# Loading the first context pair in two transfers around the key matrix, and making its first parts before the matrix's

### What does this kernel compute?

```python
# block 1 attention; q is layernorm(x), k = v = context c
kh = einsum('bcn,oc->bon', c, Wk)          # 8 heads of 64: key logits (512 x 512 per batch)
kh = softmax(kh, axis=-1)
context = einsum('bhdn,bhen->bhde', kh, vh)
...
# whole computation
x = x + tanh(g_xattn[0]) * block0_attention(layernorm(x), c)
x = x + tanh(g_ffn[0])   * block0_ffn(layernorm(x))
x = x + tanh(g_xattn[1]) * block1_attention(layernorm(x), c)
x = x + tanh(g_ffn[1])   * block1_ffn(layernorm(x))
```

### Which lines change?

The first pair's rows of the context were one load of 128 partitions, issued second. Now they are two loads of 64 partitions each: batch 0's is issued first, then the key matrix, then batch 1's. The load of the second pair, formerly `c1`, is now called `c2`; each later load is one issue further back. In VectorE's list `cl0` goes ahead of `kw`, and in ScalarE's `ch0` goes ahead of `kw`; nothing else is reordered. GpSimd's and TensorE's lists stay as they are.

```diff
 VECTOR
-kw cl0 kl00 kl01 kl10 id kt00 kl11 sx0 sx1 mx ...
+cl0 kw kl00 kl01 kl10 id kt00 kl11 sx0 sx1 mx ...
 SCALAR
-kw ch0 ch1 ch3 ch2 kl00 kl01 kl10 cw kl11 ...
+ch0 kw ch1 ch3 ch2 kl00 kl01 kl10 cw kl11 ...
 block.sync
+            load("c0", c[half(0), 0], t["c"][half(0), :])
             load("k1", k1[:], t["k1"])
-            load("c0", c[:, 0], rows_of("c", 0))
+            load("c1", c[half(1), 0], t["c"][half(1), :])
             load("const", const[:], t["const"])
-            load("c1", c[:, 1], rows_of("c", 1))
+            load("c2", c[:, 1], rows_of("c", 1))
             load("part", part[:], t["part"])
 block.scalar
                 if k == "ch":
-                    act.wait_ge(loaded[f"c{n[0] // 2}"], 16)
+                    act.wait_ge(loaded[f"c{min(n[0], 2)}"], 16)
```

More of the change, by code:

```diff
@@ L58 @@
 VECTOR = """
-kw cl0 kl00 kl01 kl10 id kt00 kl11 sx0 sx1 mx n00 n01 bi kl20 xt0 xt1 kl21 kl30 k qm km sm00 sm01 sm10 mt0 sm11 sm20
+cl0 kw kl00 kl01 kl10 id kt00 kl11 sx0 sx1 mx n00 n01 bi kl20 xt0 xt1 kl21 kl30 k qm km sm00 sm01 sm10 mt0 sm11 sm20
 sm21 sm30 sm31 mt1 lf0 lf1 mt2 br w0 mt3 wt0 w2 wt1 wt2 wt3 at0 kl31 at1 o0 n10 o1 ft0 g0 n11 f0 ft1 n20 xl0 f1 ql00
@@ L64 @@
 SCALAR = """
-kw ch0 ch1 ch3 ch2 kl00 kl01 kl10 cw kl11 kt01 kt10 kt11 th wq xt0 kl20 kc0 xt1 wk kl21 q0 q1 kl30 vw kt20 qm km v1 v0
+ch0 kw ch1 ch3 ch2 kl00 kl01 kl10 cw kl11 kt01 kt10 kt11 th wq xt0 kl20 kc0 xt1 wk kl21 q0 q1 kl30 vw kt20 qm km v1 v0
 ow lu vm1 vm0 vo ss00 ss01 ss10 ss11 ss20 ss21 w1 ss30 ss31 qw w3 fw at0 at1 kl31 ft0 ft1 kt21 kt30 xh0 xh1 kt31 qs00
@@ L308, in build @@
         loaded = {n: sem("loaded_" + n) for n in (
-            "const", "part", "rows", "k1", "c0", "c1", "c_t", "wk", "x0", "x1", "wq", "wv", "wv1", "wo1", "q1", "wo", "la", "lb0", "wf", "gate", "lora_up", "wu")}
+            "const", "part", "rows", "k1", "c0", "c1", "c2", "c_t", "wk", "x0", "x1", "wq", "wv", "wv1", "wo1", "q1", "wo", "la", "lb0", "wf", "gate", "lora_up", "wu")}
         half_out, stored = sem("half_out"), sem("stored")
```

### Where does the old version spend its time?

One profiled execution on the slowest core, in us unless ns is written; L12 is line 12 of the kernel. 1 busy time (PEld: TensorE's weight loads), 2 busy tenths in 40 slices (PEclk: granted clock), 3 DMA queues, 4 the chain that ended last, 5 costly groups with the idle time before them and its releaser, 6 DMA issues.

```text
span 162.1 us, 3434 instructions; the slowest of 8 cores (147.6 to 162.1 us)
## 1 busy us (share of the span) xinstructions
PE 154.4 (95%) x1386; PEld 123.7 (76%) x1386; DVE 96.8 (60%) x146; ACT 86.2 (53%) x131; POOL 73.3 (45%) x60
## 2 busy tenths in 40 slices
PE   7977999999999999999999999999999999999993
PEld 5755829999898986698788788645775688789792
DVE  0499976000497992462785766898606969609422
ACT  4598959365582844166753136483856483360310
POOL 2594895906400000069173864138699194203230
PEclk9998888888888888888888888888888888885888
DMA  5999993000000642001100330000000000000011
GB/s 157 211 317 318 319 316 142 0 2 0 4 0 0 198 162 101 2 4 30 42 0 4 119 142 0 0 0 4 0 0 0 0 4 0 0 0 4 15 54 65
DMA packets 4160, 11.09 MB, mean 68 GB/s; under 512 B 1072, under 2 KB 1840, under 8 KB 3376
## 3 DMA queue, kind: packets, MB, share of 16 engines
q1 hardware_dynamic: 4144, 10.87, 21.2%
HBM read 10.34 MB, written 0.52 MB: 67 GB/s over the span
## 4 chain that ended last, share of the span: by engine, by line
PE 87%; ACT 4%; DVE 4%; issue 2%; POOL 0%; ACTq 0%; POOLq 0%
PE ps_wide L996 10%; PE ps_narrow L1003 8%; PE ps_narrow L1170 6%; PE ps_narrow L996 6%; PE ps_narrow L1014 5%; PE ps_narrow L1053 5%; PE ps_wide L1003 4%; PE ps_wide L1119 4%; PE ps_narrow L1177 3%; PE ps_wide L1296 3%; PE ps_wide L1266 3%; ACT ke L861 3%; PE ps_wide L1025 3%; PE ps_narrow L1017 3%; PE ps_narrow L1072 3%; PE ps_wide L1153 2%
## 5 line engine op out<-in xcount | busy, mean ns | idle before, releaser
L532 POOL TENSOR_TENSOR q_exp<-q_exp,q_rden 128x1024 f32<-128x1024 f32 x8 | 15.6, 1958 | 13.4 <-DVE q_rden L686 13.4
L491 POOL TENSOR_TENSOR x<-x,rows 128x512 f32<-128x512 f32 x4 | 5.1, 1277 | 32.2 <-DVE rows L579 28.0
L683 DVE TENSOR_REDUCE q_den<-q_exp 128x16 f32<-128x1024 f32 x8 | 9.6, 1199 | 7.4 <-ACT q_exp L899 7.4
L890 ACT ACTIVATE probs<-ps_wide 128x1024 f32<-128x1024 f32 x8 | 8.1, 1025 | 9.6 <-PE ps_wide L1119 7.7
L899 ACT ACTIVATE q_exp<-ps_wide 128x1024 f32<-128x1024 f32 x8 | 8.1, 1023 | 8.3 <-PE ps_wide L996 3.5
L861 ACT ACTIVATE ke<-ps_wide,neg_max_k 128x512 f32<-128x512 f32 x16 | 10.9, 687 | 3.0 <-DVE neg_max_k L607 2.3
L996 PE MATMUL ps_wide<-const,ke 128*128 128x128 f32 x64 | 9.7, 306 | 1.9 <-ACT ke L861 1.9
L836 ACT ACTIVATE v_ext<-ps_wide 128x1024 f32<-128x1024 f32 x8 | 8.1, 1025 | 6.3 <-PE ps_wide L996 6.2
L996 PEld LDWEIGHTS ps_wide<-const,ke 128*128 128x128 f32 x64 | 8.4, 156 | 3.2 <-ACT ke L861 3.1
L607 DVE TENSOR_REDUCE neg_max_k<-ps_wide 128x2 f32<-128x1024 f32 x8 | 9.5, 1216 | 1.9 <-PE ps_wide L1036 1.7
L629 DVE TENSOR_REDUCE neg_max<-ps_wide 128x16 f32<-128x1024 f32 x8 | 9.5, 1218 | 1.7 <-PE ps_wide L1091 1.7
(11 more groups left out here) (192 smaller groups left out, 417.8 us busy)
## 6 DMA issues: line engine op xcount, KB each, us to landing
wk_t<-in_wk_dram SPq DMA_DIRECT2D x1, 1024.0 KB, 9.7
wq_t<-in_wq_dram SPq DMA_DIRECT2D x1, 1024.0 KB, 12.8
wv_t<-in_wv_dram SPq DMA_DIRECT2D x1, 1024.0 KB, 15.5
wo_t<-in_wo_dram SPq DMA_DIRECT2D x1, 1024.0 KB, 16.6
wf_t<-in_wf_dram SPq DMA_DIRECT2D x1, 1024.0 KB, 4.8
wo_t<-in_wu_dram SPq DMA_DIRECT2D x1, 1024.0 KB, 4.9
c<-in_c_dram SPq DMA_DIRECT2D x2, 256.0 KB, 4.3
c_t<-in_c_t_dram SPq DMA_DIRECT2D x1, 512.0 KB, 6.9
```

Source lines behind the costliest of these rows:

```text
L532: signal(nc.gpsimd.tensor_tensor(*queries_and_denominators(buffer), ALU.mult), q_prob_ready[buffer])
L683: own.link(nc.vector.tensor_reduce(q_den[:, buffer], by_head(q_exp[buffer][:]), AX.X, ALU.add))
```

### How fast was the old version?

| | |
|---|---|
| median of 3 runs | 164.36 us (164.22 to 165.4) |
| the profiled execution's own time | 163.9 us |
| its span, slowest core (core 1) | 162.1 us |
| core 0: span, mean granted clock | 162.0 us, 0.818 |
| core 1: span, mean granted clock | 162.1 us, 0.818 |
| cores 2 to 7: span, mean granted clock | 147.6 to 148.8 us, 0.999 to 1.000 |
| core 1 busy: TensorE, VectorE, ScalarE, GpSimd | 154.4, 96.8, 86.2, 73.3 us |

### What was expected?

The wait chain from first key logits through maximum to first exponential was taken as the bound, so only an earlier exponential helps. Gains and losses summed to -0.2 to +0.45 us, likeliest none: 164.4 us, range 163.5 to 165.4.

### What happened to the run time?

Change in run time: -6.3%.

| | before | after |
|---|---|---|
| runs | 164.01 to 165.4 us, median 164.29 (6) | 153.9, 154.18, 165.07, 165.31, 166.25, 166.26 us, median 165.19 (6) |
| ratio by the comparison | | 0.9374, 95% interval 0.9347 to 0.9401: faster |
| executions with no core below a granted clock of 0.9 | none in the profiled one (two cores at 0.818) | 3 of 7 |

The ratio can only be read with one fact: the comparison takes each kernel's fastest group of runs, and for the changed kernel this is the group near 154 us in which TensorE's clock was not held down on any core, while every run of the kernel before in that set is near 164 us. So it sets runs without the hold beside runs with it. The median of all runs became slower by 0.9 us, and two of the six became faster by 10 us.

A forecast was written before the change was run, and what follows sets the result against it.

The forecast's parts named there:

- the two slow cores: Cores 0 and 1, whose first 9 us the prediction worked through; core 1 could keep 0.2 us at most, core 0 nothing.
- a way to be slower: Second pair held back and the two slow cores longer at a low clock, together 166.2 us; slower by over 1%: 0.06.
- The delay of the load: Second pair's load, ahead of the first exponential on ScalarE: either core loses up to 0.45 us if it lands one issue later.
- one more issue of 0.47 us: On the second pair's load: the added issue moves its own issue from 2.10 to about 2.57 us.
- The upper bound of +0.45 us: Slow end of the predicted sum for the whole kernel, which ran from -0.2 to +0.45 us, likeliest no change.
- full throughout this stretch: DMA engines during the kernel's start and after: claimed full, from 0.99 of their time at 13 to 20 us.
- The gain at the front: First key logits on core 1: start near 5.65 instead of 6.02 us, 0.35 us earlier, and the first maximum with them.

### Why was the prediction wrong?

**The main cause of the measured 0.94 is the clock of TensorE, not the start of the kernel.** A core whose granted clock is held at 0.81 takes about 163.0 us in the changed kernel, one that is not held 149.3 us (medians on one chip). The kernel's time is that of its slowest core, so one held pair of cores is enough for 165 us, and only an execution with none comes out at 154. In the first comparison three of the changed kernel's seven executions had no held core, and the kernel before had none such in six; the ratio sets the first beside the second. The Trainium skill, TensorE: Matmul & The Clock Gate, Part 1: The HAM clock gate, describes a peak-current limit that takes a die to 13/16 of the clock and holds it there while the load lasts. The level and the holding agree with the traces here (0.81 from about 10.5 us to the end); that it takes the whole die agrees only in part: one execution had all four cores of a die held from 60 to 65 us on, but in the kernel before cores 0 and 1 were held and cores 2 and 3 of the same die stayed at 1.000.

**Like beside like, the edit makes the kernel slower.** On the chip where both kernels had an execution without a held core, they took 152.8 us changed and 152.0 us before. Executions with held cores took 1.4 us more there (165.75 against 164.35 us) and 0.9 us more on another chip (165.22 against 164.30 us). Core by core on the first of these chips it is 163.0 against 161.9 us held, and 149.3 against 148.2 us not held.

**How much was luck.** Over all sets the changed kernel had 4 of 23 executions without a held core and the kernel before 1 of 62, but three of the four are from the first comparison. On the two other chips where both ran it was 1 of 16 against 1 of 28, which shows no difference. What is likely is weaker: fewer cores held per execution, 4.3 of 8 against 5.2 on one of these chips and 4.8 against 7.1 on the other, a difference that shuffled labels give in 0.7% of the draws. In the first comparison the four executions of the changed kernel that were held had two held cores each, and so had the only one of the kernel before whose cores are known, so that chip held few cores anyway. How much of its three free executions in seven is the edit and how much is chance stays open.

**The step that failed: the two slow cores were taken as given.** The prediction read that cores 0 and 1 ran at 0.818 and reasoned about the microseconds within that clock. It named the clock only as a way to be slower. The same page showed six cores done at 148 us, and an execution in which the hold sets in on no core takes 152 to 154 us as a whole; the hold set in at 10 to 11 us, right behind the stretch that the change rearranges. A branch near 152 to 154 us had to be in it, with a chance.

**The delay of the load was the right mechanism, sized by half, and its cause is more than the issue.** The prediction said that ScalarE takes its steps in order, that the second pair's high parts stand before the first exponential, and that a later second pair would eat the gain. They do. It allowed for one more issue of 0.47 us. The transfers of half the partitions and the loads next to them take 0.48 to 0.59 us to issue instead of 0.38 to 0.43, the second pair is issued 1.0 us later (3.07 to 3.12 against 2.10 us), and the first exponential starts 0.94 us later by the median of the cores (0.3 to 0.8 us later in four further profiled executions with these loads, two of them with the pause filled). The upper bound of +0.45 us was +0.9 to +1.4 us in the held executions. With that load put ahead of the constants the held executions took 164.6 us, 0.26 over the kernel before on that chip, where the changed kernel took 165.75 us.

The later issue alone does not do it. With the first pair split and the matrix still first, the second pair was issued as late as 2.96 to 3.00 us and yet landed as in the kernel before (high parts at 7.75 against 7.76 us by the median), and held executions took only 0.4 us more. What differs is the rate: from 1 to 7 us a core's DMA moved 1.13 to 1.17 MB with the old loads, 1.04 MB with the split alone, and 0.91 to 0.97 MB with batch 0's half ahead of the matrix (means of the cores). The prediction had called the DMA engines full throughout this stretch, from a row of 13 to 20 us; from 5 to 6 us they were busy 0.70 of their time in the kernel before. Why they move less with the small load first stays open. The Trainium skill, DMA: Bandwidth & Descriptors, Rules for kernel authors, advises against two transfers to disjoint halves of the partitions, as they share the same engines. The traces agree: with the split alone, the high part of the second half waited for its load and started at 5.40 to 5.92 us, where the one load of both halves had landed by 4.86 us at the latest in the kernel before.

**The gain at the front was there on core 1 and not on the median core.** The first logits were to start 0.35 us earlier, since the matrix would land only 0.45 us later. On core 1, from which this was worked out, they did: 5.66 instead of 6.02 us. But over the cores the matrix's high part started 0.87 us later by the median (4.87 against 4.0 us), and the first logits at 6.37 instead of 6.16 us, spread over 5.66 to 7.03 us where they had been within 5.96 to 6.36. And even core 1 could not keep the gain, as its second pair came 0.82 us later (8.16 against 7.34 us).

**What stays open: by which part of the edit the holds became rarer, if they did.** Shown is one lever: five matmuls of real data in TensorE's pause between the first key logits and the first transposes, at about 9.3 us, raised the held cores from 4.0 to 7.1 on the same chip, so work on TensorE just when the hold sets in brings more cores into it. Whether the data matter or any work would do wasn't settled: products of zeros were run only on a chip where the kernel before had 7.5 held cores already. The reverse isn't shown. A pause lengthened on ScalarE gave 3.3 against 4.0 held cores on one chip and 7.3 against 7.5 on another; the split without the new order gave 3.1 against 4.0. The drop to 1.2 GHz that follows a long pause isn't needed for a free execution: with the second pair's load put ahead of the constants the pause was short again, the profiled execution had no such drop in its first 25 us, and yet it was free, as were 2 of 6 executions. Nor does the drop end a hold (0.81 again after it on core 0 of the kernel before). Whether it is less TensorE work before 10 us or the wider spread of the cores was not separated.

### What carries over to other kernels?

When a profile on all cores shows some cores at a lower granted clock, the time has two levels, and every forecast needs both with a chance each: here some 14 us of hold stood against 1 us of anything the edit did on an undisturbed core. A ratio between executions of different levels says nothing of the edit. Judge an edit by three numbers: the time of executions with held cores, the time of cores that aren't held, and how many cores are held, the last beside the kernel before on the same chip, since chips differed from 4.0 to 7.5 held cores with the same kernel. And before splitting a load to get its first half sooner, look at what the later loads feed: here each half took longer to issue than a whole load had, and the second pair, which the first exponential waits behind, came 0.9 us later, where 0.35 us were to be gained.

### What did the runs show of the hardware?

- In eight of the eleven profiled executions cores were held at 0.81. In seven the hold set in 10.0 to 11.5 us from the span's start, once in the middle of a pause of 3.7 us of the core's TensorE; in one it came between 60 and 65 us. It never ended before the span did. The cores go by neighbouring pairs (0 and 1, 2 and 3, 4 and 5, 6 and 7): in 137 of the 138 executions whose cores are on record, both cores of a pair are below 0.9 or neither is.
- Chips differ: the same kernel had 4.0, 5.2, 7.1 and 7.5 held cores of 8 on four chips, and 163.8 to 165.6 us almost everywhere, since the slowest core hides how many are held.
- A load of 64 partitions by 512 floats, half the bytes, took SyncE 0.55 us to issue as the first instruction, where the first load of 128 partitions took 0.38 us, and the load issued after it took 0.56 instead of 0.42 us.
